# A graph layer and an expert-attention layer: the softmax denominators summed on TensorE alone

## The chip, the cores and the metric

One Trainium2 chip, of which the program uses one core. The metric is device time in microseconds (us) of one execution. Of the kernel before there are three timed runs and one profiled execution.

## What is computed

Sixteen batches `x` of 512 positions by 128 features, each with a 512 by 512 adjacency matrix. A graph layer comes first, then an attention layer with four heads; each head has four experts (four query projections over one key and one value), and each expert's attention is causal over 512 positions. Cut to the part around the change:

```
q = einsum('bnsd,neod->bneso', sx, wq)      # 4 heads n, 4 experts e, width d = 32
k, v = einsum(sx, wk), einsum(sx, wv)
scores = einsum('bnesd,bntd->bnest', q, k) * d ** 0.5 + causal
att = softmax(scores, axis=-1)              # exp(scores - max) / sum
qkv = einsum('bnest,bntd->bnesd', att, v)
gs = softmax(out @ gate_w + gate_b)         # mixes the four experts
```

The denominator of the softmax is the sum over the 512 keys of exp(score - max), for each head, expert and query.

## The kernel before

The work is 64 blocks, one for each head of each batch (16 x 4). A loop over batches `v` runs each engine through `k` = 0 to 3 (one block each) and, in each `k`, through 16 slots `s`. Tables of numbers set what each engine does in each slot: a place (k, s) is written (2,6) for k = 2, slot 6. Every engine walks the same tables in order and waits on semaphores where it needs another's result; nothing is scheduled by a tool. A block of attention is spread over four steps of `k` (lags): with lag 0 its maxima are computed, with lag 1 the maxima are transposed, with lag 2 its scores, exponentials and first values, with lag 3 the rest, its sums and its outputs. So in every `k` four blocks overlap.

- **Maxima.** TensorE computes each score tile once into MX (three PSUM banks; `maxima`, L679 and the mask L683), VectorE takes the row maximum (`reduce_max`, L1022), 11 tiles a block. TensorE then transposes the 16 columns of maxima (name "mT", L731); ScalarE writes the high part `mhi` (L896), VectorE the low part `mlo` (L1101), and two DMAs of the SP queue carry them into two rows of QT, which the second score matmul needs (`m_in`).
- **Scores and exponentials.** TensorE computes the transposed scores, keys on partitions, into ST (two banks; L694, mask L697); ScalarE's Exp writes them to `PT` (L881), 11 chunks a block. PT holds, for the key chunk t = 0 to 3 (128 keys each) and each expert, the 512 - 128 t queries that may see the chunk.
- **Values** (`values`, L709): O += V[t] x PT[t], for each expert a matmul with 32 columns of weights, put in its own 32 columns of the array, so that the four experts' matmuls stand side by side. Chunk 0 runs in slot 6, chunk 1 in slot 11, chunks 2 and 3 in slot 0 of the next k. VectorE masks the result to `Om` (L1261).
- **Denominators.** Keys are on partitions, so the sum over 512 keys is a sum over chunks and over partitions. `add_chunk` (L557) adds the four chunks elementwise into `psum`: chunk 1 and chunk 2 on GpSimd, chunk 3 on VectorE (`ADD_SLOT`). TensorE sums over partitions with a matrix of ones (name "L"): the first 128 queries, which chunk 0 alone concerns, from PT (L753), the other 384 from `psum` (L757), after a wait for the additions. ScalarE copies the result to `Lsb`, TensorE transposes it ("LT"), VectorE takes reciprocals to `rL`.
- **Side uses.** Everything else that TensorE writes goes through SH, two PSUM banks in turn. `USES` lists name, k, slot, bank. A use waits until the last reader of its bank is done (`shared`). "q" is the query projection (L737; read by ScalarE as `qhi` and then VectorE as `qlo`, L1107), "nat0" and "nat1" the transposed outputs (L745), "xnT", "hu", "msg", "xn2T", "sxT", "kT", "v" the next batch's preparation, "fxT", "h1T", "h2", "foT", "fg" the tail of a batch three earlier.
- **GpSimd** has, beside the additions, the powers for layer norms (`power`, L617), the mixing of experts (`mix_head`, L532 to L540) and the elementwise products of the tail (`product`).
- **SP** issues all DMAs, in order. In each k it loads queries and keys, then stores the maxima, then the new queries.

VectorE's work for the layer norms, the gates and the tail is placed by `VECTOR_AT`. It is the same before and after.

Of the kernel before, what the change touches and what calls it, by code (L numbers as in the profile page):

```python
# [19 lines left out]
ALU = mybir.AluOpType  # L20
# [7 lines left out]
B, S, H = 16, 512, 128  # L28
NH, NE = 4, 4
D = H // NH  # L30
P = 128
# [26 lines left out]

AV_SLOT = [6, 11, 16, 16]

ADD_SLOT = [10, 16, 19]


USES = [
# [8 lines left out]
]  # L73

V_SLOT, OM_SLOT = 7, 0
# [159 lines left out]
def head(v, k, lag):  # L235

    return (v, k - lag) if k >= lag else (v - 1, k - lag + 4)
# [21 lines left out]
def build(nc, x, adj, w_mu, w_p, w_d, w_r, out):  # L259
    ctx = ExitStack()  # L260
    with ctx:
        def sb(name, shape, dt=F32):
            return ctx.enter_context(nc.sbuf_tensor(name, shape, dt))

        def sem(name):
            return ctx.enter_context(nc.semaphore(name))
# [59 lines left out]
        mhi = sb("mhi", [J, P], F16)  # L326
        mlo = sb("mlo", [J, P], F16)
        PT = sb("PT", [P, 2, PT_W])
        psum = sb("psum", [P, NE, S - P])
        mrep = sb("mrep", [P, NH, S], BF16)  # L330
        Om = sb("Om", [P, S])
        Lsb = sb("Lsb", [P, S])
# [60 lines left out]
        mx_free = sem("max_scores_reduced")  # L393
        st_full = sem("scores_full")
        exp_done = sem("exp_done")
        added = sem("probabilities_added")
        o_done = sem("outputs_done")
        mhi_done = sem("max_high")
        v_copied = sem("v_copied")
# [27 lines left out]
        def _(sp):  # L427
# [22 lines left out]
            def body(ph, v):  # L450
                for k in range(4):

                    if ph.att if k < 3 else ph.prep:
                        load_query(*ahead(v, k, 1))
                        load_keys(*ahead(v, k, 1))
                    if ph.att:

                        ready(nz_out, (v + 1) * 16)
                        ready(om_done, (v - 1) * 4 + k + 1)
                        sp.dma_start(mrep[:, k, :], nz_dram[D * k:D * k + D].unsqueeze(0).to_broadcast([NE, D, S])  # L460
                                     ).then_inc(mask_in[k], 16)
                    if ph.block(k, 1):
                        b, n = head(v, k, 1)
                        bank, c = use_count(ph, v, "mT", k)
                        ready(sh_free[bank], c + 1)
                        sp.dma_start(QT[96:97, n].rearrange("r e (c s) -> r (e c) s", s=P), mhi[:]).then_inc(m_in[n], 16)
                        sp.dma_start(QT[97:98, n].rearrange("r e (c s) -> r (e c) s", s=P), mlo[:]
                                     ).then_inc(m_in[n], 16)
                    if ph.query(k):
                        b, n = ahead(v, k, LOOK)  # L470
                        bank, c = use_count(ph, v, "q", k)
                        ready(sh_free[bank], c + 1)

                        ready(q_in[(n + 2) % NH], (b + 1 if n >= 2 else b) * 32)

                        for r, part in enumerate((qhi, qlo)):
                            sp.dma_start(q_dram[n % 2, r].rearrange("d e s -> e d s"), part[:]).then_inc(q_out, 16)
                    if k == 1 and ph.prep:
                        ready(g_dve.sem, g_dve.after(v + 1, "x2"))
                        keep(x2ring, v + 1, x2[:].rearrange("p c f -> p (c f)"), x2_kept)  # L480
                        if ph.load:
                            loads(v + 2)
                    if k == 3 and ph.prep:
                        ready(g_dve.sem, g_dve.after(v + 1, "nz"))
                        for m in range(NH):
                            ready(mask_in[m], (v + 1) * 16)
                        sp.dma_start(nz_dram, nzT[:]).then_inc(nz_out, 16)
                    if k == 3 and ph.prev:
                        ready(x_pool.sem, x_pool.after(v - 1, "mixed3"))
                        keep(mixring, v - 1, mixed[:].rearrange("p c n d -> p (c n d)"), mix_kept)  # L490
                    if k == 3:
                        for t, b in tails(ph, v, tail_a, tail_b):
                            ready(t.dve.sem, t.dve.after(b, "out"))
                            ob = out[b] if isinstance(b, int) else out[bass.ds(b, 1)].rearrange("a s f -> (a s) f")
                            sp.dma_start(ob.rearrange("(c p) f -> p c f", p=P), t.out.rearrange("p (c f) -> p c f", c=C)
                                         ).then_inc(out_done, 16)

            def keep(ring, b, src, done):
                size = ring.shape[1]
# [23 lines left out]
        def mix_head(eng, b, n):  # L523
# [14 lines left out]
            if n == 0:  # L538
                wait(eng, mix_kept, b * 16)
            eng.tensor_tensor(mixed[:, :, n, :], half[:, n % 2, :, 0, :], half[:, n % 2, :, 1, :],  # L540
                              ALU.add).then_inc(x_pool.sem, 1)

        def add_chunk(eng, ph, v, k, b, n, t):

            i = b * 4 + n
            eng.wait_ge(exp_done, i * 11 + LAST_CHUNK[t] + 1)
            w = S - P * t
            new = PT[:, n % 2, PT_OFF[t]:PT_OFF[t] + NE * w].rearrange("p (e s) -> p e s", e=NE)
            if t == 1:
                if ph.has("L", k):  # L550
                    bank, c = use_count(ph, v, "L", k)
                    eng.wait_ge(sh_full[bank], c + 1)
                old = PT[:, n % 2, 0:NE * S].rearrange("p (e s) -> p e s", e=NE)[:, :, P:S]
            else:
                eng.wait_ge(added, i * 3 + t - 1)
                old = psum[:, :, P * (t - 1):S - P]
            eng.tensor_tensor(psum[:, :, P * (t - 1):S - P], old, new, ALU.add).then_inc(added, 1)  # L557

        def product(eng, ph, v, t, b, step):

# [24 lines left out]
        def _(pool):  # L585
# [33 lines left out]
            def body(ph, v):  # L619
                for k in range(4):  # L620
                    for s in range(SLOTS):
                        at = (k, s)
                        for t, slot in enumerate(ADD_SLOT[0:2]):
                            lag = 2 + slot // SLOTS
                            if slot % SLOTS == s and ph.block(k, lag):
                                add_chunk(pool, ph, v, k, *head(v, k, lag), t + 1)
                        if ph.prep and at == POOL_AT["rs"]:
                            pool.wait_ge(g_dve.sem, g_dve.after(v + 1, "var"))
                            power(g_pool, rs[:], ve[:])
                        if ph.prep and at == POOL_AT["rs2"]:  # L630
                            pool.wait_ge(g_dve.sem, g_dve.after(v + 1, "var2"))
                            power(g_pool, rs[:], ve[:])
                        for n in range(NH):
                            if ph.prev and at == POOL_AT[f"mix{n}"] and not ph.ending:
                                mix_head(pool, v - 1, n)
                        for t, b in tails(ph, v, tail_a, tail_b):
                            tail(ph, v, t, b, at)
# [15 lines left out]
        def _(pe):  # L653
# [4 lines left out]
            def body(ph, v):  # L658
# [66 lines left out]
                def shared_use(name, k):  # L725
# [22 lines left out]
                    elif name == "L":  # L748

                        b, n = head(v, k, 3)  # L750
                        dst, full = shared(name, k)
                        for e in range(NE):
                            nc.tensor.matmul(dst[D * e:D * e + D, 0:P], ones[:], PT[:, n % 2, e * S:e * S + P],  # L753
                                             start=True, stop=True)
                        pe.wait_ge(added, (b * 4 + n + 1) * 3)
                        for e in range(NE):
                            mm = nc.tensor.matmul(dst[D * e:D * e + D, P:S], ones[:], psum[:, e, :], start=True, stop=True)  # L757
                        mm.then_inc(full, 1)
                    elif name == "LT":
                        b, n = head(v, k, 3)  # L760
# [222 lines left out]
        def _(dve):  # L983
# [21 lines left out]
            def body(ph, v):  # L1005
# [238 lines left out]
                for k in range(4):  # L1244
                    for s in range(SLOTS):
                        at = (k, s)
                        if ph.att:
                            for pos in range(TILES):
                                if MAX_SLOT[pos] == s:
                                    reduce_max(v, k, pos)  # L1250
                        lag = 2 + ADD_SLOT[2] // SLOTS
                        if ADD_SLOT[2] % SLOTS == s and ph.block(k, lag):
                            add_chunk(dve, ph, v, k, *head(v, k, lag), C - 1)
                        if ph.block(k, 3) and s == OM_SLOT:
                            b, n = head(v, k, 3)
                            dve.wait_ge(o_done, b * 4 + n + 1)
# [54 lines left out]
```

## Time and profile before

| | |
|---|---|
| timed runs | 1305.96, 1310.55, 1312.59 us (median 1310.55) |
| profiled execution | 1309.88 us, its span 1307.9 us |
| TensorE clock granted, mean | 0.947 of full |
| TensorE matmuls busy | 1102.6 us (84%) |
| VectorE busy | 1065.4 us (81%) |
| GpSimd busy | 737.3 us (56%) |
| ScalarE busy | 636.8 us (49%) |
| DMA queue, share of 16 engines | 27.5% |

The profiled execution's own time is 2.0 us more than its span. Busy times are unions over an engine's instructions. fp32 matmuls are recorded as two instructions each, so four matmuls appear as x8. Idle time of TensorE (PE) before an instruction is given in brackets, with the instruction that ended the wait. Line numbers are those of the kernel before; those of the changed kernel are lower by up to 22.

### The profile page before, as it was taken

How to read it: one execution, taken by the hardware profiler on the slowest of the kernel's cores; microseconds unless marked ns; L12 is line 12 of the kernel's file. 1: busy time of each engine (PE TensorE's matmuls, PEld its weight loads, DVE VectorE, ACT ScalarE, POOL GpSimd, SP SyncE). 2: the span in 40 equal slices, each digit the busy share in tenths (PEclk: the TensorE clock that was granted, in tenths of full speed). 3: DMA queues.
4: the chain of work that ended last, by engine and by line, in shares of the span. 5: the costliest groups of instructions: out<-in, count | busy, mean ns of one | idle time of the engine just before them, and what ended most of it. 6: DMA issues, size and time to landing. Idle time of an engine off the chain costs nothing. (4 is left out here: it accounts for less than half of the span.)

```text
span 1307.9 us, 28683 instructions
## 1 busy us (share of the span) xinstructions
PE 1102.6 (84%) x8468; PEld 621.9 (48%) x8560; DVE 1065.4 (81%) x2237; ACT 636.8 (49%) x1330; POOL 737.3 (56%) x475
## 2 busy tenths in 40 slices
PE   4799797988989888898989898898988889887723
PEld 2445363554545455454545445454545545444312
DVE  3577777988988887888988888898888889897675
ACT  1245454645555464545545554555546454554411
POOL 2033353647565574757557475856567475858421
PEclk8789898999999999999999999999999999999855
DMA  3343233232413323231423323241232222130000
GB/s 103 96 118 106 65 85 97 71 94 73 117 47 89 92 79 91 74 111 44 124 58 86 97 69 103 66 124 47 86 96 80 91 79 68 54 94 22 1 16 16
DMA packets 81892, 102.33 MB, mean 78 GB/s; under 512 B 11700, under 2 KB 61364, under 8 KB 81844
## 3 DMA queue, kind: packets, MB, share of 16 engines
q1 hardware_dynamic: 81844, 101.72, 27.5%
q8 instruction: 26, 0.43, 0.1%
q14 instruction: 22, 0.18, 0.0%
HBM read 63.41 MB, written 23.07 MB: 66 GB/s over the span
## 5 line engine op out<-in xcount | busy, mean ns | idle before, releaser
L1022 DVE TENSOR_REDUCE mx<-MX 128x1 f32<-128x384 f32 (+3 forms) x704 | 430.7, 635 | 98.8 <-PE MX L683 85.7
L881 ACT ACTIVATE PT<-ST 128x512 f32<-128x512 f32 (+1 forms) x704 | 361.5, 557 | 150.4 <-PE ST L697 146.8
L557 POOL TENSOR_TENSOR psum<-PT 128x1536 f32<-128x1536 f32 x64 | 220.2, 3440 | 160.5 <-ACT PT L881 155.3
L679 PE MATMUL MX<-KT,QT 96*128 96x512 f16 (+3 forms) x1024 | 258.6, 306 | 44.7 <-DVE mx L1022 40.6
L694 PE MATMUL ST<-QT,KT 98*128 98x512 f16 (+1 forms) x704 | 240.0, 369 | 3.5 <-ACT PT L881 1.2
L709 PE MATMUL O<-PT,V 128*32 128x512 f32 (+3 forms) x2048 | 182.5, 446 | 15.6 <-ACT PT L881 15.2
L679 PEld LDWEIGHTS MX<-KT,QT 96*128 96x128 f16 x1024 | 92.3, 99 | 213.5 <-DVE mx L1022 92.6
L683 PE MATMUL MX<-maskneg,identb 128*128 128x128 bf16 (+2 forms) x676 | 163.4, 242 | 0.0
L617 POOL TENSOR_TENSOR trs<-tve,mhalf 128x16 f32<-128x16 f32 x30 | 87.3, 2909 | 126.5 <-DVE tve L1178 124.9
L557 POOL TENSOR_TENSOR psum<-psum,PT 128x1024 f32<-128x1024 f32 x64 | 150.7, 2355 | 2.1 <-ACT PT L881 1.2
L697 PE MATMUL ST<-masknegT,identb 128*128 128x128 bf16 (+1 forms) x640 | 149.4, 233 | 0.0
L617 POOL TENSOR_TENSOR rs<-ve,mhalf 128x4 f32<-128x4 f32 x32 | 32.5, 1016 | 167.8 <-DVE ve L1035 166.6
L745 PE MATMUL SH<-nat_w,Om 128*128 128x144 f32 x512 | 97.5, 315 | 23.2 <-DVE mlo L1101 13.0
L913 ACT COPY nat<-SH 128x288 f32<-128x288 f32 x128 | 51.0, 398 | 122.2 <-PE SH L745 73.5
L745 PEld LDWEIGHTS SH<-nat_w,Om 128*128 128x128 f32 x512 | 73.3, 198 | 71.3 <-DVE mlo L1101 18.7
L694 PEld LDWEIGHTS ST<-QT,KT 98*128 98x128 f16 x704 | 70.4, 100 | 72.1 <-ACT PT L881 23.1
L709 PEld LDWEIGHTS O<-PT,V 128*32 128x32 f32 x2048 | 45.6, 109 | 83.6 <-issue 36.7
L697 PEld LDWEIGHTS ST<-masknegT,identb 128*128 128x128 bf16 x704 | 70.5, 100 | 18.2 <-issue 9.9
L683 PEld LDWEIGHTS MX<-maskneg,identb 128*128 128x128 bf16 x704 | 69.7, 99 | 10.9 <-issue 0.9
L737 PE MATMUL SH<-sxT,wq_s 128*128 128x512 f32 x128 | 72.0, 645 | 2.3 <-DVE klo L1111 1.5
L532 POOL TENSOR_TENSOR prod<-nat,lw 128x512 f32<-128x512 f32 x60 | 63.0, 1051 | 16.0 <-DVE lw L1154 16.0
L784 PE MATMUL SH<-hS,adj_f 128*128 128x130 f32 x512 | 63.4, 278 | 8.3 <-DVE qlo L1107 7.8
(179 smaller groups left out, 1758.0 us busy)
## 6 DMA issues: line engine op xcount, KB each, us to landing
QT<-q_scratch SPq DMA_DIRECT2D x128, 256.0 KB, 3.9
adj_i<-adj SPq DMA_DIRECT2D x16, 1024.0 KB, 6.9
q_scratch<-qhi SPq DMA_DIRECT2D x64, 128.0 KB
q_scratch<-qlo SPq DMA_DIRECT2D x64, 128.0 KB
mrep<-nonzero_scratch SPq DMA_DIRECT2D x64, 128.0 KB
xin<-x SPq DMA_DIRECT2D x16, 256.0 KB, 2.9
x2ring<-x SPq DMA_DIRECT2D x16, 256.0 KB, 2.5
KT<-khi SPq DMA_DIRECT2D x128, 32.0 KB, 3.1
```

Of the source, the lines that this page charges most:

```text
L557: eng.tensor_tensor(psum[:, :, P * (t - 1):S - P], old, new, ALU.add).then_inc(added, 1)
L617: pool.tensor_tensor(dst, src, mhalf[:, 0:src.shape[-1]], ALU.pow).then_inc(steps.sem, 1)
L679: nc.tensor.matmul(MX[:, mx_bank(n, pos), i * w:i * w + w], QT[0:96, n, e0 + i, P * c:P * c + P], KT[0:96, n, 0:w], start=(i == 0), stop=F ...
L683: nc.tensor.matmul(diag, identb[:], maskneg[:, 0:ne, :], start=False, stop=True).then_inc(mx_full, 1)
L694: nc.tensor.matmul(bank, KT[:, n, P * t:P * t + P], QT[0:98, n, e0:e0 + ne, P * t:S], start=True, stop=False)
L697: nc.tensor.matmul(bank[:, :, 0:P], identb[:], masknegT[:, 0:ne, :], start=False, stop=True).then_inc(st_full, 1)
L709: mm = nc.tensor.matmul(O[D * e:D * e + D, P * t:S], V[:, n, t, :], PT[:, n % 2, a:a + w], start=(t == 0), stop=(t == C - 1))
L737: nc.tensor.matmul(dst, wq_s[:, n, :], sxT[:], start=True, stop=True).then_inc(full, 1)
L745: mm = nc.tensor.matmul(dst[:, i * NATW:i * NATW + NATW], Om[:, c * P:c * P + P], nat_w[:, n, :], start=True, stop=True)
L784: mm = nc.tensor.matmul(dst[:, i * 130:i * 130 + 130], adj_f[:, ic, jc * P:jc * P + P], hS[:, ic, 0:130], start=(ic == 0), stop=(ic == C - 1))
L881: nc.scalar.activation(PT[:, n % 2, a:a + ne * w], ST[:, (11 * n + c) % 2, 0:ne * w], ACT.Exp, scale=SCALE).then_inc(exp_done, 1)
L1022: nc.vector.tensor_reduce(mx[:, n % 2, e0:e0 + ne, c], tile, AX.X, ALU.max).then_inc(mx_free, 1)
```

## The change

The sum over chunks leaves GpSimd and VectorE. TensorE multiplies each chunk of PT by the ones and accumulates in PSUM, in the same shapes as the values. `psum`, its semaphore and `ADD_SLOT` are gone. In `USES`, "mT" and "L" move to slot 6 for every k, which puts them right behind the values of chunk 0; banks are chosen anew, "q" moves from (2,6) to (2,7), "nat1" from (1,6) to (1,7), "LT" from (2,8) to (2,9). SP follows the table: it stores the new queries ahead of the maxima except in k = 2.

```diff
-ADD_SLOT = [10, 16, 19]
 USES = [
-    ("mT", 0, 0, 1), ("q", 0, 1, 0), ("nat0", 0, 1, 1), ("nat1", 0, 3, 1), ("xnT", 0, 7, 0), ("L", 0, 7, 1),
+    ("q", 0, 1, 0), ("nat0", 0, 1, 1), ("nat1", 0, 3, 1), ("mT", 0, 6, 0), ("L", 0, 6, 1), ("xnT", 0, 7, 0),
...
-    ("xn2T", 2, 0, 0), ("h2", 2, 1, 1), ("sxT", 2, 3, 0), ("h2_b", 2, 3, 1), ("mT", 2, 4, 1), ("q", 2, 6, 0),
-    ("L", 2, 7, 1), ("nat0", 2, 8, 0), ("LT", 2, 8, 1), ("kT", 2, 10, 0), ("nat1", 2, 11, 1),
+    ("xn2T", 2, 0, 0), ("h2", 2, 1, 1), ("sxT", 2, 3, 0), ("h2_b", 2, 3, 1), ("mT", 2, 6, 1), ("L", 2, 6, 0), ("q", 2, 7, 1),
+    ("nat0", 2, 8, 0), ("LT", 2, 9, 1), ("kT", 2, 10, 0), ("nat1", 2, 11, 1),
...
-                        for e in range(NE):
-                            nc.tensor.matmul(dst[D * e:D * e + D, 0:P], ones[:], PT[:, n % 2, e * S:e * S + P],
-                                             start=True, stop=True)
-                        pe.wait_ge(added, (b * 4 + n + 1) * 3)
-                        for e in range(NE):
-                            mm = nc.tensor.matmul(dst[D * e:D * e + D, P:S], ones[:], psum[:, e, :], start=True, stop=True)
+                        for t in range(C):
+                            w = S - P * t
+                            for e in range(NE):
+                                a = PT_OFF[t] + e * w
+                                mm = nc.tensor.matmul(dst[D * e:D * e + D, P * t:S], ones[:], PT[:, n % 2, a:a + w],
+                                                      start=(t == 0), stop=(t == C - 1))
                         mm.then_inc(full, 1)
...
-                            if slot % SLOTS == s and ph.block(k, lag):
-                                add_chunk(pool, ph, v, k, *head(v, k, lag), t + 1)
...
-                        if ADD_SLOT[2] % SLOTS == s and ph.block(k, lag):
-                            add_chunk(dve, ph, v, k, *head(v, k, lag), C - 1)
```

TensorE at (2,6) to (2,7) in the loop over batches, before. SH<-sxT,wq_s is "q", SH<-PT,ones and SH<-psum,ones are "L":

```order
L709 MATMUL O<-PT,V 32x512 x4
L668 REGISTER_ALU
L737 MATMUL SH<-sxT,wq_s 128x512
L227 REGISTER_ALU
L679 MATMUL MX<-KT,QT 128x256 x2
L683 MATMUL MX<-maskneg,identb 128x2x128
L227 REGISTER_ALU
L753 MATMUL SH<-PT,ones 32x128 x4
L755 REGISTER_ALU
L757 MATMUL SH<-psum,ones 32x384 x4
```

The same place with the change, from behind the values of chunk 0 on (SH<-ident,mx is "mT"):

```order
L712 MATMUL SH<-ident,mx 16x128
L225 REGISTER_ALU
L737 MATMUL SH<-PT,ones 32x512 x4
L737 MATMUL SH<-PT,ones 32x384 x4
L737 MATMUL SH<-PT,ones 32x256 x4
L737 MATMUL SH<-PT,ones 32x128 x4
L225 REGISTER_ALU
L660 MATMUL MX<-KT,QT 128x256 x2
L664 MATMUL MX<-maskneg,identb 128x2x128
L225 REGISTER_ALU
L718 MATMUL SH<-sxT,wq_s 128x512
```

The eight matmuls of the sum have become sixteen, none of which waits for `psum`; "mT" came from slot 4 to just ahead of them, and "q" went from ahead of them to behind them, into the bank that "mT" had.

TensorE at (0,0) and (0,1), before:

```order
L709 MATMUL O<-PT,V 32x128 x4
L728 ISA
L227 ISA
L731 MATMUL SH<-ident,mx 16x128
L694 MATMUL ST<-QT,KT 128x512
L697 MATMUL ST<-masknegT,identb 128x128
L679 MATMUL MX<-KT,QT 128x384
L683 MATMUL MX<-maskneg,identb 128x128
L227 REGISTER_ALU
L737 MATMUL SH<-sxT,wq_s 128x512
L227 REGISTER_ALU
L745 MATMUL SH<-nat_w,Om 128x144 x2
```

and with the change:

```order
L690 MATMUL O<-PT,V 32x128 x4
L675 MATMUL ST<-QT,KT 128x512
L678 MATMUL ST<-masknegT,identb 128x128
L660 MATMUL MX<-KT,QT 128x384
L664 MATMUL MX<-maskneg,identb 128x128
L225 ISA
L718 MATMUL SH<-sxT,wq_s 128x512
```

"mT" is gone from here, so "nat0", which uses its bank next, no longer follows it.

GpSimd at (1,8) to (1,15), before:

```order
L617 TENSOR_TENSOR rs<-ve,mhalf 128x4
L546 ISA
L552 REGISTER_ALU
L557 TENSOR_TENSOR psum<-PT 128x1536
L576 REGISTER_ALU
L577 REGISTER_ALU
L578 TENSOR_TENSOR h1m<-h1r,nzf 128x512
```

and with the change:

```order
L602 TENSOR_TENSOR rs<-ve,mhalf 128x4
L562 ISA
L562 REGISTER_ALU
L563 TENSOR_TENSOR h1m<-h1r,nzf 128x512
```

The addition that stood between the power and the tail's product is gone; so are all others, and GpSimd's remaining instructions keep their order.

## Rows read from the trace of the kernel before

**Rows 1.** 100 to 1200 us: length, busy PE, PEld, DVE, ACT, POOL; clock, DMA share, GB/s
```profile
100.00:1200.00 1100.00, 983.79 (x7789) 553.17 (x7872) 934.65 (x1960) 579.57 (x1220) 678.62 (x427) 0.99 0.29 82
```

**Rows 2.** Waits of TensorE in one batch, 686.7 to 761 us: total, times, longest
```profile
PE MX L679 <- DVE mx L1022: 2.0, 2, 1.3
PE SH L745 <- DVE mlo L1101: 1.0, 1, 1.0
PE SH L753 <- DVE mlo L1101: 0.9, 1, 0.9
PE O L709 <- ACT PT L881: 0.9, 1, 0.9
PE SH L745 <- DVE qlo L1107: 0.8, 1, 0.8
PE SH L784 <- DVE qlo L1107: 0.7, 1, 0.7
PE SH L753 <- DVE qlo L1107: 0.6, 1, 0.6
PE SH L716 <- ACT nat L913: 0.4, 1, 0.4
```

**Rows 3.** Timeline of TensorE, values of chunk 0 and denominators, k = 3
```profile
756.14 1.07 PE L709 MATMUL O<-PT,V 128*32 128x512 f32 x8
757.18 0.39 PE L679 MATMUL MX<-KT,QT 96*128 96x256 f16 x2
...
759.34 0.43 PE L753 MATMUL SH<-PT,ones 128*32 128x128 f32 x8 [0.60 <-DVE qlo L1107]
759.59 0.83 PE L757 MATMUL SH<-psum,ones 128*32 128x384 f32 x8
760.35 0.34 PE L679 MATMUL MX<-KT,QT 96*128 96x384 f16 x1
```

**Rows 4.** Timeline of TensorE, a query projection of full width and its follower
```profile
754.47 1.02 PE L737 MATMUL SH<-sxT,wq_s 128*128 128x512 f32 x2
755.33 0.33 PE L694 MATMUL ST<-QT,KT 98*128 98x384 f16 x1
```

**Rows 5.** Timelines of GpSimd, VectorE and TensorE, 725.8 to 731 us
```profile
725.85 3.43 POOL L557 TENSOR_TENSOR psum<-PT 128x1536 f32<-128x1536 f32 x1
...
726.54 3.60 DVE L1040 TENSOR_SCALAR xn<-x,mv,rs 128x128 f32<-128x128 f32 x4
...
730.79 0.34 PE L679 MATMUL MX<-KT,QT 96*128 96x384 f16 x1 [1.29 <-DVE mx L1022]
```

**Rows 6.** Lines of VectorE: count, shortest/median/longest ns, first and last start
```profile
L557 DVE TENSOR_TENSOR psum<-psum,PT x64: 673/681/1046, 87.5 to 1238.9; 128x512 f32<-128x512 f32 x64
L1040 DVE TENSOR_SCALAR xn<-x,mv,rs x64: 331/336/2858, 24.0 to 1101.1; 128x128 f32<-128x128 f32 x64
L1152 DVE TENSOR_TENSOR lw<-lex,lrec x16: 224/1653/1817, 158.6 to 1250.2; 128x64 f32<-128x64 f32 x16
L1182 DVE TENSOR_TENSOR txs<-txc,trs x30: 683/692/2848, 262.9 to 1291.3; 128x512 f32<-128x512 f32 x30
```

**Rows 7.** First and last of eight stretches with the clock at half (columns of rows 1)
```profile
135.10:138.40 3.30, 3.30 (x25) 1.85 (x24) 1.94 (x4) 0.43 (x1) 0.00 (x0) 0.50 0.15 42
...
667.70:670.80 3.10, 3.10 (x15) 2.42 (x14) 0.97 (x4) 1.31 (x3) 1.16 (x1) 0.50 0.18 52
```

**Rows 8.** Timeline of VectorE, 1220 to 1234 us, behind the last blocks
```profile
1220.51 2.85 DVE L1182 TENSOR_TENSOR txs<-txc,trs 128x512 f32<-128x512 f32 x1 [1.94 <-POOL trs L617]
...
1228.36 3.30 DVE L1203 TENSOR_SCALAR nzf<-fxT 128x512 f32<-128x512 f32 x1 [0.22 <-ACT fxT L938]
...
1231.79 2.61 DVE L578 TENSOR_TENSOR h1m<-h1r,nzf 128x512 f32<-128x512 f32 x1
```

**Rows 9.** The tile mlo: its DMAs from issue to landing
```profile
DMA to landing us min/median/max: 1.7/2.7/3.7
```

**Rows 10.** Timeline of VectorE, the low part of the maxima, k = 2
```profile
740.28 0.27 DVE L1101 SCALAR_TENSOR_TENSOR mlo<-SH,mhi 16x128 f16<-16x128 f32 x1
```

More of the change, by code:

```diff
@@ L328, in build @@
         PT = sb("PT", [P, 2, PT_W])
-        psum = sb("psum", [P, NE, S - P])
         mrep = sb("mrep", [P, NH, S], BF16)
@@ L395, in build @@
         exp_done = sem("exp_done")
-        added = sem("probabilities_added")
         o_done = sem("outputs_done")
@@ L461, in body @@
                                      ).then_inc(mask_in[k], 16)
[L462 to L477, printed above, removed]
+                    order = [name for name, uk, _, _ in USES if uk == k and name in ("mT", "q")]
+                    for name in order:
+                        if name == "mT" and ph.block(k, 1):
+                            store_max(ph, v, k)
+                        if name == "q" and ph.query(k):
+                            store_query(ph, v, k)
                     if k == 1 and ph.prep:
@@ L496, in body, with store_max, store_query @@
                                          ).then_inc(out_done, 16)
+            def store_max(ph, v, k):
+                b, n = head(v, k, 1)
+                bank, c = use_count(ph, v, "mT", k)
+                ready(sh_free[bank], c + 1)
+                sp.dma_start(QT[96:97, n].rearrange("r e (c s) -> r (e c) s", s=P), mhi[:]).then_inc(m_in[n], 16)
+                sp.dma_start(QT[97:98, n].rearrange("r e (c s) -> r (e c) s", s=P), mlo[:]).then_inc(m_in[n], 16)
+            def store_query(ph, v, k):
+                b, n = ahead(v, k, LOOK)
+                bank, c = use_count(ph, v, "q", k)
+                ready(sh_free[bank], c + 1)
+                ready(q_in[(n + 2) % NH], (b + 1 if n >= 2 else b) * 32)
+                for r, part in enumerate((qhi, qlo)):
+                    sp.dma_start(q_dram[n % 2, r].rearrange("d e s -> e d s"), part[:]).then_inc(q_out, 16)
             def keep(ring, b, src, done):
@@ L541, in mix_head @@
                               ALU.add).then_inc(x_pool.sem, 1)
[L543 to L557, printed above, removed]
         def product(eng, ph, v, t, b, step):
@@ L622, in body @@
                         at = (k, s)
-                        for t, slot in enumerate(ADD_SLOT[0:2]):
-                            lag = 2 + slot // SLOTS
-                            if slot % SLOTS == s and ph.block(k, lag):
-                                add_chunk(pool, ph, v, k, *head(v, k, lag), t + 1)
                         if ph.prep and at == POOL_AT["rs"]:
@@ L1250, in body @@
                                     reduce_max(v, k, pos)
-                        lag = 2 + ADD_SLOT[2] // SLOTS
-                        if ADD_SLOT[2] % SLOTS == s and ph.block(k, lag):
-                            add_chunk(dve, ph, v, k, *head(v, k, lag), C - 1)
                         if ph.block(k, 3) and s == OM_SLOT:
```

8 rows, old and new, of the table USES are left out of this document.

## The prediction

> **What bounds the kernel now.** I read the busy table by stretch first. Between 100 and 1200 us, where batch follows batch in one rhythm, TensorE is busy 983.8 of 1100 us, which leaves it idle 116 us, and VectorE is busy 934.7 us, GpSimd 678.6 us, ScalarE only 579.6 us [rows 1]. So two engines are near their limit, and the question is which waits for which. The waits of TensorE in one batch of 74.3 us (686.7 to 761) answer it: of 7.3 us, 6.0 us end with an instruction of VectorE (maxima not yet reduced, `mlo` or `qlo` not yet read out of a bank), 0.9 us with an exponential and 0.4 us with a copy of ScalarE [rows 2]. Yet VectorE idles too, so what delays TensorE is not VectorE's sum of work but the places at which it is late. The timelines show one: GpSimd starts an addition at 725.85 and holds for 3.43 us; VectorE's four normalisations of `xn`, started in it, take 3.60 us together, though the median one takes 336 ns, 1.3 us for four; and TensorE then waits 1.29 us for a bank of maxima [rows 5, 6].
>
> The sum is made against the profiled execution's own 1309.9 us (span 1307.9), which stands 0.7 us under the median 1310.55 of the three runs. About 0.5%, 6.5 us, is what a measurement of this kernel can tell from no change.
>
> **What the change adds to TensorE.** The price is from start to start, since matmuls overlap at their ends. The values of chunk 0, the same shape as the new sum's first group, take 757.18 - 756.14 = 1.04 us for four experts by 512 columns; the old sum takes 759.59 - 759.34 = 0.25 us for four by 128 and 760.35 - 759.59 = 0.76 us for four by 384, 1.01 us together [rows 3]. The group of 256 I take at half that of 512, 0.52 us. The new sum is 1.04 + 0.76 + 0.52 + 0.25 = 2.57 us, 1.56 us more a block. Of the 64 sums 60 lie between 100 and 1200 us: **+94 us**. That is on the path: TensorE has only 116 us of idle there. A full-width query projection of 512 columns takes 755.33 - 754.47 = 0.86 us [rows 4], so four quarter-width matmuls side by side at 1.04 us are not quite a full-width one.
>
> The Trainium skill (TensorEngine Tiling (Array Packing), Overview) puts the gain of four 32-column tiles at up to 4x, by which the four would cost one full-width matmul. By it the new sum would be 0.86 x 1280 / 512 = 2.15 us and the increase 1.29 us a block, 77 us instead of 94; the trace's 1.04 us says otherwise, and the sum goes by it.
>
> **What it takes from VectorE and GpSimd.** VectorE loses 64 additions of 681 ns median [rows 6], 2.7 us and more a batch. GpSimd loses the 3.43 us addition and its smaller fellow in each block [rows 5]. With them goes what they do to VectorE: `xn` at up to 2858 ns against 331, `lw` at a median of 1653 ns against 224 [rows 6]. In a batch that is 3.60 - 1.34 = 2.3 us for `xn` and 1.4 us for `lw`; with the additions 6.4 us of VectorE's time in 74.3. By itself this is worth nothing, since VectorE is not what ends a batch; it is worth what TensorE no longer waits.
>
> **What TensorE no longer waits**, wait by wait [rows 2]:
> - Maxima, 2.0 us: 1.29 us of it is the `xn` stall [rows 5] and goes; of the other 0.7 us, behind the tail's steps of k = 3, I keep 0.2.
> - nat0 <- `mlo`, 1.0 us: "mT" no longer stands ahead of it in its bank. It still needs `Om`, which VectorE makes just before: keep 0.5.
> - L <- `mlo`, 0.9 us at k = 2, and L <- `qlo`, 0.6 us at k = 3: at k = 2 the sum's bank was last used three slots earlier, by "sxT"; at k = 3 it still follows "q", but with the values of chunk 0 between, and VectorE is by then over 2 us earlier for want of the `lw` stall and of the addition. Both go.
> - nat0 <- `qlo`, 0.8 us at k = 2: "q" is now in the other bank. It waits for the copy `Lsb` instead, with the 0.86 us of "q" in between: goes.
> - msg <- `qlo`, 0.7 us: same order as before, keep 0.6. Values <- exponential, 0.9 us: ScalarE is behind the gate's chain on VectorE, partly eased: keep 0.5. foT <- nat, 0.4 us: the copy waited for GpSimd's mixing, itself late by `lw`: goes.
>
> That keeps 1.8 us; I add 0.5 us a batch for waits that the new order makes and I don't see: 2.3 us, and for the 15 batches between 100 and 1200 us 34 us in place of 116: **-82 us**.
>
> **The new places.** "mT" is transposed behind the values of chunk 0, and its reader on VectorE works while TensorE makes the sum, 2.57 us; the next use of its bank ("xnT", "nat1", "q", "foT" in slot 7) waits for that reader. At k = 2 `mlo`, before at 740.28 [rows 10], now comes behind the tail's variance and one more maximum, with one addition of 0.68 us [rows 6] gone from ahead of it; "q", which waits for it, comes 1.6 us later too, behind the longer sum. This costs nothing as long as VectorE is not over 2.5 us behind at slot 6. Behind `mlo` on SP hang two DMAs that land 2.7 us after issue, 3.7 at most [rows 9]; the scores that need them start ten slots later, some 11 us in an 18.6 us block: hidden. The stores of the queries have moved ahead of those of the maxima on SP, are ready by slot 3, and are loaded a block later: nothing. The loads of the next `x` and adjacency, issued at k = 1, now queue behind the maxima of slot 6; they are not wanted before the next batch: nothing. ScalarE stands at the `Lsb` copy during the 2.57 us of the sum, with the exponentials of slot 9 behind it, which TensorE has not made yet either: nothing.
>
> **Clock.** Between 100 and 1200 us the granted clock falls to half in eight stretches of 3.4 us, one of them double, from 135 to 667 us, with TensorE busy all through them [rows 7]: half of some 31 us is lost, 15 us. The last, from 667.7, lies a batch ahead of 742 us, just behind the waits for `mlo` and `qlo` at k = 2 [rows 2, 10]. Those are gaps that I let go; I take **-12 us** and keep 0 and -15 as bounds.
>
> **Ends.** From 1205 us VectorE and GpSimd lead. There `txs` takes 2.85 us, `nzf` 3.30 and `h1m` 2.61 [rows 8], where a product of this size takes 0.69 us by the median of `txs` [rows 6]: 6.7 us of stall, plus two additions of 0.68 us in the same chain; the larger sums, the last at half clock, give back 1 to 3 us, partly where TensorE stood idle. **-7 us**, between -10 and 0.
>
> Sum: 94 - 82 - 12 - 7 = -7, from 1309.9: **1303 us**. ScalarE's work stays as it is.
>
> **The rivals.**
> - *The waits stay in part.* VectorE's stalls move instead of going: GpSimd keeps its powers and products, now started at once behind VectorE's results and so beside its next instructions, and the burst of values, "mT" and sum (3.7 us) bunches the maxima behind it. With 4.0 us of idle a batch left instead of 2.3: 1303 + 26 = 1329 us. For it: GpSimd was busy 679 of 1100 us [rows 1], of which the 60 long additions of 3.43 us [rows 5] are 206. Against: the stall that TensorE felt was one of the longest additions [rows 5], and what stays is shorter. The Trainium skill (SBUF — State Buffer, Who interferes with whom) calls the pair of SBUF ports that VectorE shares with GpSimd an exclusive lock, held for a whole instruction by whichever engine starts first. By it every remaining product can still block VectorE for its whole length.
> - *Slower by a new wait.* VectorE is late with `mlo` in slot 6, and the next use of the bank waits behind the sum, in each block. At the size of the old waits for it, 1.0 us [rows 2], that is 1303 + 64 = 1367 us. It decides from 0.22 us a block, which reaches 1317. For it: the wait existed twice a batch. Against: 2.57 us of sum now cover it, where nothing did.
> - *All waits go.* VectorE and GpSimd have so much slack that 1 us a batch is left: 1303 - 20 = 1283 us.
> - That the change does not do what it says I exclude: the sums are in the order of TensorE as written.
>
> **How the numbers follow.** The forecast has 0.52, with an own range of 1290 to 1317 us from its bounds (clock 0 to -15, ends 0 to -10, idle 1.5 to 3.2 a batch); waits that stay 0.22, the new wait 0.12, all waits gone 0.14. Under 1304 us lie all of the last and 0.29 of the forecast: faster 0.43. Up to 1317 us lie 0.23 of the forecast: same 0.23. Slower: 0.22 + 0.12 = 0.34. The range leaves out half of the last case and the far part of the new wait: 1282 to 1340 us.
>
> **What would show it.** Right: L takes 2.5 to 2.6 us a block, TensorE's busy time between 100 and 1200 us is over 95%, its idle time under 40 us, `xn` and `lw` at their shortest, no stretch at half clock after 240 us. The rival on `mlo` would show as waits of "xnT", "nat1", "q" or "foT" for it, the first rival as waits for maxima over 2 us a batch. I am wrong if the sum costs more than its shape's values, or if TensorE's idle time stays over 60 us.

## The result: faster by 2.7%, more than forecast

| | before | changed |
|---|---|---|
| timed runs, median (lowest to highest) | 1310.59 us (1305.96 to 1312.59), 4 runs | 1274.51 us (1272.67 to 1276.01), 4 runs |
| ratio, 95% interval | | 0.9729 [0.9700, 0.9758] |
| span of the profiled execution | 1307.9 us | 1270.7 us |
| idle of TensorE in one steady batch | 8.1 of 74.3 us | 2.3 of 73.0 us |

The forecast was 1303 us with a range of 1282 to 1340; the result lies 28.5 us under the forecast and outside the range. The sign was right, the size was not.

From the profile page of the changed kernel, the busy times and the granted clock in 40 slices:

```profile
PE 1157.7 (91%) x9584; PEld 648.4 (51%) x9584; DVE 916.3 (72%) x2173; ACT 635.7 (50%) x1330; POOL 363.5 (29%) x347
...
PEclk8789999999999999999999999999999999999956
```

GpSimd halved and VectorE lost 149 us, of which its own 64 additions, 765 ns on the average, are only 48.9. TensorE gained 55 us of busy time and is now the engine that sets the pace. The changed kernel's busy time by stretch (length, then PE, PEld, DVE, ACT, POOL, clock, DMA share, GB/s), the steady part and one batch:

```profile
100.00:1165.00 1065.00, 1034.28 (x8802) 577.17 (x8803) 800.42 (x1896) 576.55 (x1214) 330.01 (x304) 1.00 0.30 85
...
739.40:812.40 73.00, 70.73 (x600) 39.65 (x599) 55.76 (x134) 39.45 (x84) 24.41 (x23) 1.00 0.31 87
```

TensorE is busy 97% of the steady part, idle 30.7 us in all, where [rows 1] had 116. The batch's 70.7 us outside waits stand against 66.2 before (74.3 less 8.1). Its waits in that batch, total, times, longest:

```profile
PE SH L726 <- DVE Om L1239: 0.9, 1, 0.9
PE SH L718 <- DVE mlo L1082: 0.5, 1, 0.5
PE O L690 <- ACT PT L862: 0.4, 1, 0.4
PE SH L737 <- DVE qlo L1088: 0.2, 1, 0.2
PE ST L675 <- ACT PT L862: 0.2, 1, 0.2
```

Of the eight lines of [rows 2] none for a maximum is left; nat0 at (0,1) still waits 0.9 us, now for `Om`; and "q" at (2,7) has a new one, 0.5 us for `mlo`, because "mT" now holds its bank just before. VectorE's stalls are gone (count, shortest/median/longest ns), to be read against [rows 6]:

```profile
L1021 DVE TENSOR_SCALAR xn<-x,mv,rs x64: 253/339/346, 24.1 to 1071.1; 128x128 f32<-128x128 f32 x64
L1133 DVE TENSOR_TENSOR lw<-lex,lrec x16: 224/224/226, 155.1 to 1213.4; 128x64 f32<-128x64 f32 x16
```

The sum itself, in the timeline of TensorE at the place of [rows 3] (k = 3), with its follower:

```profile
806.90 1.07 PE L690 MATMUL O<-PT,V 128*32 128x512 f32 x8
807.90 0.28 PE L712 MATMUL SH<-ident,mx 128*16 128x128 f32 x1
808.39 2.36 PE L737 MATMUL SH<-PT,ones 128*32 128x512 f32 x32 [0.21 <-DVE qlo L1088]
810.69 0.39 PE L660 MATMUL MX<-KT,QT 96*128 96x256 f16 x2
```

From start to start it takes 810.69 - 808.39 = 2.30 us, not 2.57.

### The profile page after: what moved, and what is told of

It is laid out like the page before. It is cut to its first block and busy times, and to the rows that moved or that the text cites. A ratio compares the mean times of both kernels' runs of the same rounds, so it can differ in the third digit from the quotient of the medians.

```text
span 1270.7 us, 30286 instructions
## 1 busy us (share of the span) xinstructions
PE 1157.7 (91%) x9584; PEld 648.4 (51%) x9584; DVE 916.3 (72%) x2173; ACT 635.7 (50%) x1330; POOL 363.5 (29%) x347
## 3 DMA queue, kind: packets, MB, share of 16 engines
q1 hardware_dynamic: 81844, 101.72, 28.5%
## 5 line engine op out<-in xcount | busy, mean ns | idle before, releaser
L664 PE MATMUL MX<-maskneg,identb 128*128 128x128 bf16 (+2 forms) x704 | 173.5, 247 | 0.0
L678 PE MATMUL ST<-masknegT,identb 128*128 128x128 bf16 (+2 forms) x704 | 172.0, 244 | 0.0
L737 PE MATMUL SH<-PT,ones 128*32 128x512 f32 (+3 forms) x2048 | 151.1, 435 | 2.6 <-DVE qlo L1088 2.6
L660 PEld LDWEIGHTS MX<-KT,QT 96*128 96x128 f16 x1024 | 89.7, 98 | 110.9 <-issue 50.3
L726 PE MATMUL SH<-nat_w,Om 128*128 128x144 f32 x512 | 93.0, 304 | 16.1 <-DVE Om L1239 11.4
L737 PEld LDWEIGHTS SH<-PT,ones 128*32 128x32 f32 x2048 | 60.1, 109 | 85.6 <-issue 63.2
L726 PEld LDWEIGHTS SH<-nat_w,Om 128*128 128x128 f32 x512 | 70.4, 191 | 50.8 <-issue 35.2
L888 ACT COPY Lsb<-SH 128x512 f32<-128x512 f32 x64 | 37.5, 586 | 106.5 <-PE SH L737 106.5
L894 ACT COPY nat<-SH 128x288 f32<-128x288 f32 x128 | 51.1, 399 | 72.2 <-PE SH L726 41.0
L1088 DVE TENSOR_TENSOR qlo<-SH,qhi 128x512 f16<-128x512 f32 x64 | 44.1, 689 | 55.7 <-ACT qhi L882 55.7
```

Source lines behind the costliest of these rows:

```text
L660: nc.tensor.matmul(MX[:, mx_bank(n, pos), i * w:i * w + w], QT[0:96, n, e0 + i, P * c:P * c + P], KT[0:96, n, 0:w], start=(i == 0), stop=F ...
L664: nc.tensor.matmul(diag, identb[:], maskneg[:, 0:ne, :], start=False, stop=True).then_inc(mx_full, 1)
L678: nc.tensor.matmul(bank[:, :, 0:P], identb[:], masknegT[:, 0:ne, :], start=False, stop=True).then_inc(st_full, 1)
L726: mm = nc.tensor.matmul(dst[:, i * NATW:i * NATW + NATW], Om[:, c * P:c * P + P], nat_w[:, n, :], start=True, stop=True)
L737: mm = nc.tensor.matmul(dst[D * e:D * e + D, P * t:S], ones[:], PT[:, n % 2, a:a + w], start=(t == 0), stop=(t == C - 1))
```

## Where the 37 us came from

From one batch's first "v" matmul to the next one's, over the 14 batches that lie between 92 and 1132 us before, TensorE's time splits into idle time (here "waits", shorter gaps included), time lost to the half clock, and the rest. Counted over the records of the trace:

| per 14 batches, us | before | changed | difference | forecast, scaled to 14 |
|---|---|---|---|---|
| the sum (1.00 and 2.295 us a block) | 56.1 | 128.5 | +72 | +87 |
| waits | 108.5 | 28.3 | -80 | -76 |
| half clock | 15.4 | 0 | -15 | -12 |
| other work on TensorE | 859.5 | 852.9 | -7 | 0 |
| length | 1039.5 | 1009.6 | -30 | -1 |
| ahead of and behind them | 268.4 | 261.1 | -7 | -7 |

The ends came out as forecast, the waits within 4 us, and the clock within 3. What was off most is the price of the sum, by 15 us, and the other work, by 7. Much of those 7 us is waiting too, booked as work, as is shown further down.

## Experiments

TensorE's column is one steady batch of each: its length, and the part outside waits. "Dead" is work that nothing reads. All compute the whole output. The kernel before was timed again beside each group of runs, so its median has a range.

| | median, us | ratio to before, 95% | batch, outside waits, idle |
|---|---|---|---|
| before | 1307.9 to 1312.9 | 1 | 74.3, 66.2, 8.1 |
| changed | 1274.5 | 0.9729 [0.9700, 0.9758] | 73.0, 70.7, 2.3 |
| e1 sum only | 1262.4 | 0.9646 [0.9604, 0.9688] | 72.2, 70.4, 1.8 |
| e2 order only | 1351.2 | 1.0325 [1.0268, 1.0382] | 76.4, 66.7, 9.7 |
| e3 changed, dead additions | 1382.9 | 1.0568 [1.0519, 1.0617] | 79.1, 71.6, 7.5 |
| e4 changed, mT ahead of values | 1275.8 | 0.9747 [0.9703, 0.9792] | 73.2, 70.0, 3.2 |
| e5 e1 + GpSimd's additions | 1334.3 | 1.0176 [1.0140, 1.0213] | 76.1, 71.4, 4.7 |
| e6 e1 + VectorE's addition | 1277.1 | 0.9734 [0.9703, 0.9764] | 73.2, 70.6, 2.6 |
| e7 e1, sum in two pieces | 1286.4 | 0.9801 [0.9769, 0.9832] | 73.7, 71.7, 2.0 |
| e8 e1, sum behind the values | 1290.9 | 0.9840 [0.9809, 0.9870] | 74.6, 69.8, 4.8 |
| e9 e1 + all additions | 1351.1 | 1.0318 [1.0301, 1.0335] | 77.2, 71.6, 5.6 |
| e10 nat0 later, two sums moved | 1256.1 | 0.9605 [0.9589, 0.9621] | 71.7, 70.1, 1.6 |

**e1, the sum without the new places.** `USES` as before, the SP order as before; only the sum and the additions are changed:

```diff
-                        pe.wait_ge(added, (b * 4 + n + 1) * 3)
-                        for e in range(NE):
-                            mm = nc.tensor.matmul(dst[D * e:D * e + D, P:S], ones[:], psum[:, e, :], start=True, stop=True)
+                        for t in range(C):
+                            w = S - P * t
+                            for e in range(NE):
+                                a = PT_OFF[t] + e * w
+                                mm = nc.tensor.matmul(dst[D * e:D * e + D, P * t:S], ones[:], PT[:, n % 2, a:a + w],
+                                                      start=(t == 0), stop=(t == C - 1))
```

> The sum on TensorE alone, with the order and banks of the kernel before (mT at slots 0, 0, 4, 1; L at slot 7). If the gain comes from VectorE and GpSimd being relieved (theory A), most of it is here: 1280 to 1292 us, xn and lw at their shortest, with the waits nat0 <- mlo (1.0 us a batch) and one of L left. If it comes from the new places (theory B), it stays near the kernel before or above, 1300 to 1330 us, since the sum adds 77 to 94 us. On the price of the sum: theory 1 (a group of 32-column matmuls pays some 0.15 us where it ends and full-width work follows, and the four groups of a sum pay it once) has 2.3 us from its first matmul to its follower; theory 2 (each group costs what the values' group costs) has 2.57 us.

1262.4 us, 18 us under the low end of what theory A said, and 12 us better than the whole change. So the new places are worth nothing here: they cost about 12 us. TensorE's timeline of e1 at k = 3, values, maxima, "foT", sum:

```profile
726.81 1.06 PE L687 MATMUL O<-PT,V 128*32 128x512 f32 x8
727.81 0.39 PE L657 MATMUL MX<-KT,QT 96*128 96x256 f16 x2
728.04 0.27 PE L661 MATMUL MX<-maskneg,identb 128*128 128x256 bf16 x1
728.15 0.60 PE L694 MATMUL SH<-ident,fo 128*128 128x128 f32 x4
728.68 2.36 PE L734 MATMUL SH<-PT,ones 128*32 128x512 f32 x32
730.97 0.34 PE L657 MATMUL MX<-KT,QT 96*128 96x384 f16 x1
```

The 0.6 us for `qlo` and the 0.4 us for "nat" of [rows 2] stood at this very place. They are gone without any bank having moved. The waits of one batch:

```profile
PE SH L723 <- DVE mlo L1079: 0.9, 1, 0.9
PE O L687 <- ACT PT L859: 0.4, 1, 0.4
PE SH L734 <- DVE mlo L1079: 0.3, 1, 0.3
```

Of the eight lines of [rows 2] three are left, nat0 <- `mlo` with 0.9 us for 1.0, values <- exponential with 0.4 for 0.9, the sum <- `mlo` with 0.3 for 0.9. The others went with the additions alone, in the same places and banks.

**e2, the new places without the sum.** `USES`, SP's order and all else as in the change, with `add_chunk`, its three calls and the sum over `psum` of before:

```diff
+                        pe.wait_ge(added, (b * 4 + n + 1) * 3)
+                        for e in range(NE):
+                            mm = nc.tensor.matmul(dst[D * e:D * e + D, P:S], ones[:], psum[:, e, :], start=True, stop=True)
```

> The new places and banks, with the additions on GpSimd and VectorE and the sum over psum as in the kernel before. Theory A: 1295 to 1315 us, xn and lw still stalled (2.8 and 1.65 us), TensorE idle over 80 us between 100 and 1200 us. Theory B: 1240 to 1275 us, since the waits on mlo and qlo go and nothing is added to TensorE.

Slower than before by 43 us, outside what either theory said, and the largest surprise. The waits of TensorE in one batch of e2, the four longest:

```profile
PE SH L742 <- DVE mlo L1106: 2.4, 1, 2.4
PE SH L750 <- DVE mlo L1106: 1.4, 1, 1.4
PE SH L758 <- DVE qlo L1112: 1.0, 1, 1.0
PE SH L750 <- DVE Om L1266: 1.0, 1, 1.0
```

L742 of e2 is "q", at (2,7), in the bank that "mT" leaves only when `mlo` is made, which VectorE, loaded as before, makes late. This is the rival of the prediction, the new wait for `mlo` behind the sum. It is large only where VectorE is behind: here 2.4 us, with VectorE relieved 0.5. The waits are about half of what e2 lost: over the 14 batches it is 40 us longer than the kernel before, of which 22 us are idle time and 15 us more time lost to the half clock, which here comes in some 16 stretches instead of eight.

**e3, the dead additions in the changed kernel.** The three `add_chunk` calls of before, their result read by no one; the exponentials wait for them two blocks later, so PT isn't overwritten under them:

```diff
                         wait(act, o_done, b * 4 + n - 1)
+                        wait(act, added, (b * 4 + n - 1) * 3)
```

> The changed kernel with all three additions a block put back as work that nothing reads (the sum stays on TensorE alone). Theory A: VectorE's stalls and its 2.7 us a batch are back and so is a good part of TensorE's idle time: 1295 to 1340 us. Theory B: under 1285 us.

1382.9 us, 43 us above theory A's range: taking the additions away is worth 108 us in this order.

**e5, e6 and e9, the additions one by one, in the order of e1.**

```diff
+            eng.wait_ge(exp_done, i * 11 + LAST_CHUNK[t] + 1)
+            wait(eng, added, i * len(DEAD) + DEAD.index(t))
...
+            eng.tensor_tensor(psum[:, :, P * (t - 1):S - P], old, new, ALU.add).then_inc(added, 1)
```

`DEAD` is [1, 2] in e5 (both on GpSimd), [3] in e6 (on VectorE, with `psum` cleared once at the start), [1, 2, 3] in e9. The exponentials wait for them as in e3; in none of these traces does ScalarE wait over 0.15 us for an addition, so this wait is not the cost.

> The sum on TensorE alone in the order of before (e1_sum_only, 1262.4 us), with the two GpSimd additions a block put back as work that nothing reads; VectorE's addition stays out. Theory A1 (the gain from relief is that GpSimd's long additions no longer stall VectorE): xn at 2.8 us and lw at 1.65 us again, TensorE's idle time from 1.8 to over 4.5 us a batch, 1300 to 1335 us. Theory A2 (it is VectorE's own addition): 1262 to 1275 us.

> The same, with VectorE's one addition a block (0.68 us) put back and GpSimd's left out. Theory A1: idle time grows by under 1 us a batch, 1262 to 1278 us. Theory A2: over 1290 us.

GpSimd's two additions cost 72 us over e1, VectorE's one 15 us. So GpSimd's additions are the larger part by far, as A1 has it, though GpSimd was never near its limit. VectorE's two lines in e5 show the stall back:

```profile
L1040 DVE TENSOR_SCALAR xn<-x,mv,rs x64: 334/336/3196, 25.7 to 1124.6; 128x128 f32<-128x128 f32 x64
L1152 DVE TENSOR_TENSOR lw<-lex,lrec x16: 224/1650/1812, 164.0 to 1274.7; 128x64 f32<-128x64 f32 x16
```

In e6 their longest are 345 and 226 ns. In one batch VectorE is busy 61.8 us in e5 and 55.5 us in e1, with the same 134 instructions: 6.2 us of stall. A second way exists, that GpSimd's own results come later. It is there but smaller: TensorE idles 2.9 us more in that batch, and some 0.9 us of it, the waits for "nat" and behind it for `qlo` at k = 3, go through a copy of ScalarE that waits 3.5 us for GpSimd's product (2.1 us in e1). That product in turn waited 0.5 us for `lw`, itself stalled. No run separates the two ways; that most of the 72 us goes through the stalls is read from the traces. The Trainium skill (SBUF — State Buffer, Who interferes with whom) calls the pair of ports that VectorE shares with GpSimd an exclusive lock. It says that a VectorE instruction with two SBUF inputs contends with a GpSimd instruction that reads SBUF, as `lw` would with the additions, and that a `tensor_scalar`, as `xn` is one, contends in a two-port mode. The runs agree on the stalls, `xn` up to 3196 against 345 ns and `lw` 1650 against 225 ns by the median; in which mode `xn` runs, none shows.

> The order of before, the sum on TensorE alone, and all three additions a block put back as work that nothing reads: against the kernel before it differs by the longer sum alone. If the waits of TensorE stay what they were while it gets 1.29 us more a block (waits and work add up), it is 8.1 us idle a batch and near 1308 + 80 = 1388 us. If the longer sum gives VectorE time to catch up (part of the sum lies in what was idle), it is 5 to 7 us idle a batch and 1345 to 1370 us; with e5 and e6 added up (72 and 15 us over e1_sum_only) it is 1349 us.

1351.1 us. e5's and e6's costs add up (1262.4 + 72 + 15 = 1349). Against the kernel before, e9 differs by the longer sum, and in that its sum does not wait for the additions nor the first addition of a block for the sum before it. The first of these was small: TensorE's waits for `psum` in the kernel before are two, 4.2 us together, both after 1200 us. e9 is slower by 43 us: the 1.29 us a block are 83 us over 64 blocks, and 40 us of them lie in what was idle, 5.6 us idle a batch instead of 8.1, and some of the time at half clock is gone as well. So waits and work do not add up. That VectorE catches up while TensorE sums is my reading of it.

So the change is three steps: +43 (the sum, e9 against before), -89 (the additions gone, e1 against e9), +12 (the new places), together -34 by the medians of different sets of runs; measured -36.

**e4, e7 and e8, the price of a change of width.** The sum's four groups take 2.30 us. Theory 1: a group of 32-column matmuls pays where full-width work follows or precedes, and groups back to back pay once. e4 puts "mT" ahead of the values:

```diff
-                        if (uk, us) != (k, s) or not ph.has(name, k):
+                        if (uk, us) != (k, s) or not ph.has(name, k) or name == "mT":
...
+                        if ph.has("mT", k) and s == 6:
+                            shared_use("mT", k)
                         for t, at in enumerate(AV_SLOT):
```

> The changed kernel with the transposed maxima ahead of the values of chunk 0 instead of between them and the sum, so that values and sum stand back to back. Theory 1: the values' group of 512 columns falls from 1.00 to about 0.88 us to its follower and the transpose from 0.22 to 0.11 us, 0.23 us a block: 1258 to 1264 us. Theory 2: no change, 1272 to 1277 us.

The time did not fall: 1275.8 us, as theory 2 said. TensorE's time outside waits did, as theory 1 said, 70.7 to 70.0 us a batch, 0.19 us a block where 0.23 was expected, and the waits rose from 2.3 to 3.2 us ("mT" waits 0.8 us for its bank, which VectorE's `agg` frees). The timeline of e4, where values and sum now touch:

```profile
788.28 1.06 PE L690 MATMUL O<-PT,V 128*32 128x512 f32 x8
789.16 2.34 PE L737 MATMUL SH<-PT,ones 128*32 128x512 f32 x32
```

789.16 - 788.28 = 0.88 us for the group that takes 1.04 us in [rows 3], 1.00 us at the other three heads of that batch, and 727.81 - 726.81 = 1.00 us in e1, always in front of full-width work. e7 cuts the sum of e1 in two pieces, chunks 0 and 1 in slot 7, chunks 2 and 3 in slot 8, with full-width work between:

```diff
-                        for t in range(C):
...
+                        sums(dst, n, (0, 1))
...
+                        if s == 8 and ph.has("L", k):
+                            bank, c = use_count(ph, v, "L", k)
+                            sums(SH[:, bank], head(v, k, 3)[1], (2, 3)).then_inc(sh_full[bank], 1)
```

e8 moves the sum of e1 against the values, with "mT" where it was before:

```diff
-    ("xnT", 0, 7, 0), ("L", 0, 7, 1),
+    ("L", 0, 6, 1), ("xnT", 0, 7, 0),
```

(e8, and in the same way for k = 1 to 3; here only the two names of the line.)

> e1_sum_only with the sum cut in two: chunks 0 and 1 at slot 7, chunks 2 and 3 behind the maxima of slot 8. Theory 1 (a change from 32-column matmuls to full-width ones costs some 0.15 us, once for each change): one more change a block, so 0.6 us more a batch of TensorE's time outside waits, some 70.45 to 71.1 us, and 1270 to 1276 us. Theory 3 (there is no such cost, the sum's groups are short for another reason): the same 70.45 us, and 1260 to 1268 us with the waits for the later copy alone.

> e1_sum_only with the sum moved from slot 7 to slot 6, directly behind the values of chunk 0; all else as there. Theory 1: one change of width less a block, 0.6 us a batch less outside waits (69.8 us), 1250 to 1256 us if no wait takes its place (the low part of the maxima at k = 2 may: up to 0.5 us a batch). Theory 3: 1260 to 1268 us.

e8 has 69.8 us outside waits, about 0.15 us a block less than e1. e7 has 71.7, 1.3 us a batch or 0.32 us a block more than e1, the right way and twice the size. Theory 3 has no place for either. Their timelines at k = 0 tell what one excursion to 32 columns costs. e1, transposes, sum and follower:

```profile
746.42 0.60 PE L694 MATMUL SH<-ident,xn 128*128 128x128 f32 x4
746.95 2.36 PE L734 MATMUL SH<-PT,ones 128*32 128x512 f32 x32
749.24 0.34 PE L657 MATMUL MX<-KT,QT 96*128 96x384 f16 x1
```

e8, where the transposes stand behind the sum:

```profile
762.28 1.06 PE L687 MATMUL O<-PT,V 128*32 128x512 f32 x8
763.16 2.34 PE L734 MATMUL SH<-PT,ones 128*32 128x512 f32 x32
765.43 0.39 PE L657 MATMUL MX<-KT,QT 96*128 96x256 f16 x2
...
765.78 0.60 PE L694 MATMUL SH<-ident,xn 128*128 128x128 f32 x4
766.21 0.33 PE L657 MATMUL MX<-KT,QT 96*128 96x384 f16 x1
```

e7, the two pieces of the sum:

```profile
763.75 1.71 PE L708 MATMUL SH<-PT,ones 128*32 128x512 f32 x16
765.39 0.34 PE L657 MATMUL MX<-KT,QT 96*128 96x384 f16 x1
765.56 0.22 PE L661 MATMUL MX<-maskneg,identb 128*128 128x128 bf16 x1
765.71 0.86 PE L708 MATMUL SH<-PT,ones 128*32 128x256 f32 x16
766.50 0.34 PE L672 MATMUL ST<-QT,KT 98*128 98x384 f16 x1
```

From start to start, e8 has the values at 0.88 us for 1.00, the sum at 2.27 for 2.29, and the transposes, no longer ahead of 32-column work, at 0.43 for 0.53: 0.23 us less. e7 has the sum at 1.64 + 0.79 = 2.43 us for 2.29, and the mask ahead of its second piece at 0.15, where the same mask ahead of full-width work takes 0.06: 0.23 us more. So both agree: one excursion costs 0.23 us, 0.09 where it begins and 0.14 where it ends. The batches differ from it because short waits are booked as work (see the steps below). In e8 the sum waits at k = 2 and 3, which hides the shorter values there; that e8 met theory 1's 69.8 us to the tenth is partly luck. In e7 0.93 of the 1.27 us a batch are excursions, and part of the rest are steps ahead of what uses the later sum. As times both lose against e1: in e8 the sum stands two or three instructions nearer to "mT" and "q", and waits for their banks:

```profile
PE SH L734 <- DVE mlo L1079: 1.7, 1, 1.7
PE SH L723 <- DVE mlo L1079: 0.9, 1, 0.9
PE SH L723 <- DVE qlo L1085: 0.9, 1, 0.9
PE SH L734 <- DVE qlo L1085: 0.6, 1, 0.6
```

e8's 1290.9 us and e7's 1286.4 us are above every range given for them. e7's batch of 73.7 us explains 22 of its 24 us over e1.

**e10, a better version.** e1 with nat0 one slot later and the sum against the values only for k = 0 and 1, where e8's new waits (at k = 2 and 3) don't arise:

```diff
-    ("mT", 0, 0, 1), ("q", 0, 1, 0), ("nat0", 0, 1, 1), ("nat1", 0, 3, 1), ("xnT", 0, 7, 0), ("L", 0, 7, 1),
+    ("mT", 0, 0, 1), ("q", 0, 1, 0), ("nat0", 0, 2, 1), ("nat1", 0, 3, 1), ("L", 0, 6, 1), ("xnT", 0, 7, 0),
```

("L" moves in the same way at k = 1; at k = 2 and 3 it stays.)

> e1_sum_only with nat0 of k = 0 from slot 1 to slot 2, and the sum directly behind the values of chunk 0 for k = 0 and 1 alone, where e8_back_to_back made no new wait. Theory 1: 0.33 us a batch less outside waits (70.1 us), and the wait of nat0 for mlo, 0.9 us a batch, falls to 0.3 or less: 1246 to 1256 us. Rival: the waits move on (nat1 at slot 3, msg1), 1258 to 1264 us.

1256.1 us, 4% under the kernel before and the fastest of all, at the edge of what was said. Outside waits 70.1 us as expected. The wait at nat0 fell only from 0.9 to 0.7 us, where 0.3 or less was expected.

## The prediction, step by step

- *TensorE's waits, not VectorE's sum of work, are the bound*: right. With VectorE relieved, TensorE is 97% busy.
- *The sum, +1.56 us a block*: wrong, 1.29 us. This is the first step that failed: a term of the sum, mis-sized. The four groups were priced apart, at 1.04, 0.76, 0.52 and 0.25 us; in the new sum they take 0.88, 0.65, 0.43 and 0.33 us from start to start. 1.04 and 0.76 us, and half of 1.04 for the third, hold the end of an excursion to 32 columns, 0.11 to 0.16 us for what follows in full width, which four groups back to back pay once, at the last [rows 3; e4, e7, e8]. Worth 15 us over 14 batches, 16 over the 60 sums I counted.

  The Trainium skill (TensorEngine Tiling (Array Packing), Overview) puts the gain of four 32-column tiles at up to 4x, and the prediction's estimate from it was 0.86 us for the first group, 2.15 us for the new sum and 1.29 us for the increase. Measured are 0.88, 2.29 and 1.29 us: both sums are dearer than that estimate, by about as much, since each ends one excursion, and the increase agrees. The prediction's "the trace's 1.04 us says otherwise" read a row that held a cost of its own.
- *The work outside the sum stays as it is*: wrong, -7 us. e1, e6, e5 and e9 have the same matmuls and 1.8, 2.6, 4.7 and 5.6 us of idle time a batch, and outside it 70.4, 70.6, 71.4 and 71.6 us, about 0.3 us more for each us of waits. Most of that is waiting, booked as work. The kernel before shows how, ahead of the 1.29 us of [rows 5]:

```profile
729.00 0.22 PE L683 MATMUL MX<-maskneg,identb 128*128 128x128 bf16 x1
729.06 0.38 PE L694 MATMUL ST<-QT,KT 98*128 98x512 f16 x1
729.28 0.22 PE L697 MATMUL ST<-masknegT,identb 128*128 128x128 bf16 x1
```

  The first mask's follower starts 0.06 us after it, while the mask's record, whose end is modelled, lasts 0.22 us. The second mask's follower is held until 730.79; the trace counts 1.29 us idle from 729.50 on and calls the 0.16 us before that busy. Against the shortest steps of the same pairs of instructions, e9 has 0.9 us a batch more than e1 in steps ahead of a wait, 0.3 us in steps behind one, and nothing elsewhere. From before to changed the two fall by 0.8 and 0.2 us a batch, against some 0.4 us more in other steps. So the waits that went are worth more than the 80 us of the table. What the steps behind a wait pay for stays open.
- *Waits fall to 2.3 us a batch*: right in sum, 2.27, wrong in the reasons, so the agreement is partly luck. I gave the new banks the credit for nat0 <- `mlo`, L <- `mlo` and nat0 <- `qlo`. With the banks of before e1 loses the third and two thirds of the second. The first stays there at 0.9 us, but the changed kernel waits the same 0.9 us at that place, for `Om`. And e2, with the new banks alone, has 9.7 us of waits. Early batches, without the tail, wait 1.1 us only, which makes the steady part's 30.7 us out of my 34.
- *Half clock, -12 us*: -15, all eight stretches gone. In the changed kernel half clock is left only before 75 us and in the last 65 us (the clock's slices above).
- *Ends, -7 us*: the parts ahead of and behind the 14 batches lost 7.3 us. `txs`, `nzf` and `h1m` of [rows 8] take 0.68, 0.43 and 0.69 us.
- *The rival of waits that stay* did not occur: nothing stalls VectorE for long once GpSimd's additions are gone. *The new wait for `mlo`* is there, 0.5 us a batch instead of 4; in e2, where VectorE is loaded, it is 2.4 us. *All waits go*, 1283 us, was the nearest rival and had the wrong reason.
- The range's low end, 1282, fell short because the sum's price entered it with one value, though the prediction itself had a second price at hand, 17 us lower.
- Of its own signs, TensorE over 95% busy (97%), under 40 us idle (31), `xn` and `lw` at their shortest and no half clock after 240 us held in the steady part; "L takes 2.5 to 2.6 us" did not (2.3).

## What to carry to other kernels

An elementwise addition on an engine that seems idle can be the dearest instruction of a kernel: GpSimd's two a block cost 72 us here, most of it, by the traces, through VectorE's stalls. Try the removal of work and the new order separately: the order that came with this change costs 12 us of its own and 43 us where VectorE is still loaded. Price a group of column-tiled matmuls by its step to a neighbour of the same width, and the excursion once, apart from it, 0.23 us here. Where a trace models the ends of matmuls, compare steps from start to start, since a part of each wait is counted as busy.

## What was not expected of the hardware

- Four 32-column fp32 matmuls of 512 columns take 0.88 us in front of others of their width, 1.00 to 1.04 us in front of full-width ones; the whole sum of 1280 columns 2.29 us. A mask matmul of 128 columns takes 0.06 us in front of full-width work and 0.15 us in front of 32-column work (e7).
- The clock granted to TensorE falls from 2.4 to 1.2 GHz in eight stretches of the steady part before, where TensorE idles 8.1 us a batch. From 100 us to the last 65 us or so it does not fall in the changed kernel, e6, e7, e8 and e10, which idle 1.6 to 4.8 us a batch. e1 (1.8 us) and e4 (3.2 us) have one fall each, at 1137 and 1128 us, behind the last of the 14 batches. e5 and e9 have two and three up to 242 us, in batches that idle 6.2 to 6.6 us, and none in their later ones of 4.7 and 5.6 us. e3 (7.5 us) has eight up to 1126 us, and e2 (9.7 us) some 16 throughout. Less idle time went with fewer falls.
